# Moving three LoRA products and a weight bound into the eleventh unit of a convolution and LoRA-FFN kernel

## The chip, the cores and the metric

One Trainium2 chip, all 8 cores. Each core handles 4 of the 32 samples, with no traffic between cores. The time is that of the slowest core in device microseconds, as a median over runs.

## What is computed

```python
# x: (32, 128, 2048)
h = grouped_conv1d(x, weight, K=9, groups=4, padding=4) + (cond @ c_weight.T)[:, :, None] + bias[None, :, None]
y = h @ W_base.T + b_base                        # 2048 x 2048
z = h @ lora_A[active].T                         # 4 active experts, rank 8
alpha = softmax(log(prior) + h @ router_W[active].T + router_b)
out = x + y + sum_e alpha_e * 2.0 * (z_e @ lora_B[e].T)
```

All inputs and the output are float32, and the kernel keeps that accuracy with float16 products: each operand is scaled by a power of two taken from a bound on its rows, and split into a high and a low half. A product is then three matmuls: high by high, high by low, low by high.

## The kernel before

**Work.** Per core, the output is 2048 rows (o) by 512 columns (4 samples of 128). The 2048 rows are 16 blocks of 128, numbered from 0. The convolution fills the first third of the span, beside it the first blocks begin. The work on W_base is cut into 22 *units* (L56), numbered from 0: units 0 to 4 are blocks 0 to 4 for samples 0 and 1, units 5 to 9 the same blocks for samples 2 and 3, units 10 to 19 are blocks 5 to 14 for all samples, and units 20 and 21 are the two halves of block 15. So unit 11 is block 6, and unit 12 block 7.

**A unit on TensorE** (`unit_part`, L1084). Part 0 takes the first 8 of 16 contraction slices: for each, one matmul with the high half of W (L1103) and one with the low half (L1107). Part 1 does the other 8 slices, and part 2 takes the low half of h against the high half of W for all 16 (L1122). So a full unit is 48 matmuls of 128 x 512 into one PSUM bank, Y[0] or Y[1] by turns. Part 0 waits until VectorE has read that bank two units before (`y_free`), and parts 0 and 1 for the halves of W (`w_lo`).

**A block's weights.** SP loads 1 MB into one of 4 slots of `raw` (`load_w`). ScalarE sums each row's absolute values (L449). VectorE turns the sums (`spread_w`, L693). TensorE then makes the bound with one matmul against ones (`bound`, L1011, matmul at L1017), and every product of this kind waits for the one before it in the same bank to be taken. VectorE takes it and makes the scale (`scale_w`, L697: L625, L629, L625). ScalarE writes the high half in two pieces (`high_w`, L487), and VectorE the low half in two pieces (`low_w`, L707).

**LoRA.** The products with A and the router run beside units 7 and 8. VectorE does the softmax, and `scale_z` (L769) makes `zcat`. TensorE transposes it after unit 10 (`turn`, L1141, matmul L1144) and ScalarE copies it to `zT` (`copy_zT`, L526, instruction at L528). A *LoRA product* (`lora`, L1129, matmul L1132) is then one matmul of a block of B with `zT`, into bank b mod 3 of C. From block 3 on it waits until the add of block b - 3 has freed that bank (`l_free`). VectorE's add (`add_lora`, L728) has four pieces, one for each sample (L737), and adds to `xres`, which holds x, the bias and, from `leave`, the unit's output. `leave` (L713) makes one factor (L715) and reads the unit's bank in four pieces (L723), or two for a half unit. A block is stored by SP (`store`, L326) when both its unit and its add are done.

**Order.** Each engine runs its list in the order written, and waits are on semaphores. SP's queue has three stores, each followed by the load of x for the block 8 later, ahead of the weights of block 12. TensorE's list around the change is L1212 to L1220: unit 10, `turn`, unit 11, with the bound of block 8 between its second and third part, then products 0 to 2 (`first_loras`, L1135) and 3 to 5, then units 12 and on, each with a bound after the fourth slice. Products 6 to 8 follow unit 12, and after that one product follows each unit. VectorE's list around the change is L984 to L992: unit 10's output, `scale_w(8)`, both pieces of `low_w(8)`, add 0, unit 11's output, adds 1 and 2. The loop behind it does, for block b from 7 on, `scale_w(b + 2)`, the adds of the products issued last, `low_w(b + 2)`, `spread_w(b + 3)` and the output of block b's unit.

```python
            def lora(b):
                if b >= 3:
                    pe.wait_ge(l_free, b - 2)
...
            def first_loras():
                pe.wait_ge(zT_ready, 1)
                pe.wait_ge(b_lo, 1)
                for l in LORA_AFTER[NSPLIT]:
                    lora(l)
```

Of the kernel before, what the change touches and what calls it, by code (L numbers as in the profile page):

```python
# [68 lines left out]
def adaln_ffn(nc, xc, xr, tconv, ctx_w, cw, wt, ar, loraB, b_base, active, out):  # L69
    with ExitStack() as ctx:  # L70
# [184 lines left out]
        def sums_of(key):  # L255
            first, n = COLUMNS[key]
            bank_ = Z if B_BANK[key] == "Z" else E_
            return bank_[:, COL - NBOUND + first:COL - NBOUND + first + n]
# [9 lines left out]
        def w_half(ap, half):  # L268
            return ap[:, half * HKB * P:(half + 1) * HKB * P]
# [4 lines left out]
        def of(ts):  # L274
            return slice(ts[0] * P, ts[1] * P)
# [339 lines left out]
        def _(dve):  # L615
            step = [0]

            def link(ins):
                step[0] += 1
                ins.then_inc(dve_link, 1)  # L620
                dve.wait_ge(dve_link, step[0])

            def invert(inv, bound):

                return nc.vector.tensor_scalar(inv.bitcast(I32), bound.bitcast(I32), EXPONENT, EXPONENT,  # L625
                                               ALU.bitwise_and, ALU.bitwise_xor)

            def scale(sc, inv):
                return nc.vector.tensor_scalar(sc, inv, TOP / 2, CAP, ALU.mult, ALU.min)  # L629
# [8 lines left out]
            def take(key, inv):  # L638
                dve.wait_ge(bounded, S_AT[key])
                invert(inv, sums_of(key)).then_inc(taken, 1)  # L640
                dve.wait_ge(taken, T_AT[key])
# [55 lines left out]
            def scale_w(b):  # L697
                c = slice(b, b + 1)
                take(f"w{b}", wi[:, c])
                scale(ws[:, c], wi[:, c]).then_inc(w_scale, 1)  # L700
                dve.wait_ge(w_scale, b + 1)
                link(invert(wu[:, c], ws[:, c]))

            def low_w(b, half):
                dve.wait_ge(w_scale, b + 1)
                dve.wait_ge(w_hi, 2 * b + half + 1)
                nc.vector.scalar_tensor_tensor(out=w_half(W16[:, b % WS, 1, :], half), in0=w_half(raw[:, b % RAW, :], half),  # L707
                                               scalar=ws[:, b:b + 1], in1=w_half(W16[:, b % WS, 0, :], half),
                                               op0=ALU.mult, op1=ALU.subtract).then_inc(w_lo, 1)
# [3 lines left out]
            def leave(u):  # L713
                b, ts = UNITS[u]
                nc.vector.tensor_scalar(yinv[:, b, ts[0]:ts[1]], hu[:, ts[0]:ts[1]], wu[:, b:b + 1], 0.25, ALU.mult, ALU.mult).then_inc(y_undo, 1)  # L715
                dve.wait_ge(y_undo, u + 1)
                dve.wait_ge(biased, b + 1)
                dve.wait_ge(y_done, u + 1)
                if b in added:
                    dve.wait_ge(l_free, b + 1)  # L720
                for t in range(*ts):
                    cols = slice(t * P, (t + 1) * P)
                    ins = nc.vector.scalar_tensor_tensor(out=xres[:, b % NX, cols], in0=Y[u % 2][:, cols], scalar=yinv[:, b, t:t + 1],  # L723
                                                         in1=xres[:, b % NX, cols], op0=ALU.mult, op1=ALU.add)
                ins.then_inc(y_free, 1)
                left.add(b)

            def add_lora(b):  # L728
                if b == 0:
                    dve.wait_ge(z_ready, 2)  # L730
                dve.wait_ge(biased, b + 1)
                dve.wait_ge(l_done, b + 1)
                if b in left:
                    dve.wait_ge(y_free, LAST[b] + 1)
                for t in range(NT):
                    cols = slice(t * P, (t + 1) * P)
                    ins = nc.vector.scalar_tensor_tensor(out=xres[:, b % NX, cols], in0=C[:, b % 3, cols], scalar=linv[:, t:t + 1],  # L737
                                                         in1=xres[:, b % NX, cols], op0=ALU.mult, op1=ALU.add)
                ins.then_inc(l_free, 1)
                added.add(b)  # L740
# [243 lines left out]
            low_w(7, 1)  # L984
            leave(10)
            scale_w(8)
            low_w(8, 0)
            low_w(8, 1)
            add_lora(0)
            leave(11)  # L990
            add_lora(1)
            add_lora(2)  # L992

            for b in range(NSPLIT + 2, NOB):

# [14 lines left out]
        def _(pe):  # L1010
            def bound(key):  # L1011
                first, n = COLUMNS[key]
                pe.wait_ge(ready, R_AT[key])
                if B_PREV[key]:

                    pe.wait_ge(taken, T_AT[B_PREV[key]])
                nc.tensor.matmul(sums_of(key), ones[:, :], q4[:, :] if key == "q" else bm[:, first:first + n],  # L1017
                                 start=True, stop=True).then_inc(bounded, 1)
# [65 lines left out]
            def unit_part(u, part_, z=None, beside=None):  # L1084

                b, ts = UNITS[u]
                o = Y[u % 2][:, of(ts)]
                if part_ == 0:
                    if u == 0:
                        pe.wait_ge(ctx_left, 1)  # L1090
                        for s in range(5):
                            pe.wait_ge(h_hi[s], 1)
                    if u == NSPLIT:
                        for s in range(5, NSTEP):
                            pe.wait_ge(h_hi[s], 1)
                    if u >= 2:
                        pe.wait_ge(y_free, u - 1)
                if part_ < 2:
                    pe.wait_ge(w_lo, 2 * b + part_ + 1)
                    for kb in range(part_ * HKB, (part_ + 1) * HKB):  # L1100
                        hh = h16[:, 0, kb, ts[0]:ts[1], :].rearrange("p t c -> p (t c)")
                        w0, w1 = W16[:, b % WS, 0, kb * P:(kb + 1) * P], W16[:, b % WS, 1, kb * P:(kb + 1) * P]
                        nc.tensor.matmul(o, w0, hh, start=kb == 0, stop=False)  # L1103
                        if z:
                            next(z)
                            next(z)
                        nc.tensor.matmul(o, w1, hh, start=False, stop=False)  # L1107
                        if z:
                            next(z)
                            next(z)  # L1110
                        if beside and kb in beside:
                            beside[kb]()
                else:
                    if u == 0:
                        for s in range(5):
                            pe.wait_ge(h_lo[s], 1)
                    if u == NSPLIT:
                        for s in range(5, NSTEP):
                            pe.wait_ge(h_lo[s], 1)
                    for kb in range(KB):  # L1120
                        hl = h16[:, 1, kb, ts[0]:ts[1], :].rearrange("p t c -> p (t c)")
                        my = nc.tensor.matmul(o, W16[:, b % WS, 0, kb * P:(kb + 1) * P], hl, start=False, stop=kb == KB - 1)  # L1122
                    my.then_inc(y_done, 1)
# [5 lines left out]
# [3 lines that stand above are left out]
                nc.tensor.matmul(C[:, b % 3, :], B16[:, rows(b)], zT[:, :, :].rearrange("p t c -> p (t c)"),  # L1132
                                 start=True, stop=True).then_inc(l_done, 1)
# [7 lines that stand above are left out]
            def turn():  # L1141
                pe.wait_ge(z_ready, 1)
                for t in range(NT):
                    nc.tensor.transpose(Q[:, t * P:(t + 1) * P], zcat[:, t, :], ident[:, :]).then_inc(z_turned, 1)  # L1144
# [67 lines left out]
            unit(10)  # L1212
            turn()
            unit_part(11, 0)
            unit_part(11, 1)
            bound("w8")
            unit_part(11, 2)
            first_loras()
            for l in LORA_AFTER[NSPLIT + 1]:
                lora(l)  # L1220
            for b in range(NSPLIT + 2, NOB):
# [55 lines left out]
```

## Time and profile before

| | |
|---|---|
| Median of 3 runs | 234.49 us (233.79 to 234.81) |
| Profiled execution | 234.13 us |
| Longest span of a core in it (core 3) | 232.3 us |
| TensorE busy (core 3) | 218.2 us, 94% |
| VectorE busy | 145.4 us, 63% |
| ScalarE busy | 112.0 us, 48% |
| DMA, mean over the span | 137 GB/s |

How to read it: the span is the time from a core's first to its last instruction, and the execution's own time is a little longer than the longest span. The engines' names in the rows are PE (TensorE), PEld (its weight loads), DVE (VectorE), ACT (ScalarE), POOL (GpSimd) and SP (SyncE). A timeline gives start and duration in us, engine, line, operation, the tile written and the tiles read, and in brackets the idle time before it and what ended it. The duration of a matmul in a timeline includes its way through the array, so that consecutive ones overlap: their pace is the distance of their starts. PEclk is the granted clock of TensorE as a share of its full level.

### The profile page before, as it was taken

To read this page: it belongs to the slowest core of one execution; us is meant where nothing else is said; L and a number is where in the kernel's file an instruction comes from. 1 tells how busy PE (TensorE), PEld (TensorE's weight loads), DVE (VectorE), ACT (ScalarE), POOL (GpSimd) and SP (SyncE) were. 2 spreads that over 40 slices of the span, in tenths; PEclk is the share of its full clock that TensorE was granted. 3 is DMA by queue.
4 is the path that set the end of the run, shared out by engine and by line. 5 is a ranking of instruction groups with operands and counts; after the bars stand their busy time and mean duration, and the time that the engine had idled before them with its cause. 6 is when DMAs were issued, how large, how long until landed. Compare 5 with 4: busy or idle time off the path is not lost.

```text
span 232.3 us, 4257 instructions; the slowest of 8 cores (230.3 to 232.3 us)
## 1 busy us (share of the span) xinstructions
PE 218.2 (94%) x1662; PEld 146.2 (63%) x1662; DVE 145.4 (63%) x410; ACT 112.0 (48%) x133; POOL 17.0 (7%) x25
## 2 busy tenths in 40 slices
PE   5399999999999999999997699999999999999994
PEld 4289999898988889984442244444444444444683
DVE  5698999997999892457107475757364462822311
ACT  3585999988999951340107071708072540500000
POOL 3100379400000000000000000000000000000000
PEclk9999999999999999999999689999999999999999
DMA  6999992992755008400500437557652010101010
GB/s 132 281 331 312 311 309 69 327 280 73 213 175 206 0 0 293 164 0 3 181 0 1 135 91 273 178 129 279 229 171 101 0 45 3 48 0 45 3 68 23
DMA packets 9476, 31.83 MB, mean 137 GB/s; under 512 B 1360, under 2 KB 1872, under 8 KB 7312
## 3 DMA queue, kind: packets, MB, share of 16 engines
q1 hardware_dynamic: 9216, 30.47, 40.2%
q0 software_dynamic: 240, 1.09, 1.8%
q8 instruction: 13, 0.21, 0.4%
q14 instruction: 7, 0.06, 0.1%
HBM read 27.36 MB, written 4.19 MB: 136 GB/s over the span
## 4 chain that ended last, share of the span: by engine, by line
PE 59%; DMA 15%; DVE 8%; ACT 6%; POOL 6%; issue 4%; SPq 1%; DVEq 0%; POOLq 0%
PE Y L1103 19%; PE Y L1107 19%; PE Y L1122 17%; DMA acti<-active 5%; DMA Bsel<-loraB,bri 5%; DMA raw<-wt 3%; DMA xf<-xc 3%; POOL ARsel L423 2%; ACT junk L449 2%; DVE W L707 2%; POOL brf L429 2%; DVE xres L737 1%; PE C L1132 1%; DVE xh L670 1%; ACT W L487 1%
## 5 line engine op out<-in xcount | busy, mean ns | idle before, releaser
L1103 PE MATMUL Y<-h,W 128*128 128x256 f16 (+1 forms) x352 | 106.2, 325 | 0.2 <-DVE xres L723 0.2
L1107 PE MATMUL Y<-h,W 128*128 128x256 f16 (+1 forms) x352 | 106.1, 324 | 0.0
L487 ACT ACTIVATE W<-raw,ws 128x1024 f16<-128x1024 f32 x32 | 35.5, 1138 | 56.3 <-DVE ws L629 56.3
L1122 PE MATMUL Y<-h,W 128*128 128x256 f16 (+1 forms) x352 | 59.1, 321 | 0.0
L723 DVE SCALAR_TENSOR_TENSOR xres<-Y,yinv,xres 128x128 f32<-128x128 f32 x64 | 18.6, 345 | 50.4 <-PE Y L1122 49.9
L1103 PEld LDWEIGHTS Y<-h,W 128*128 128x128 f16 x352 | 34.7, 98 | 22.1 <-issue 1.7
L1107 PEld LDWEIGHTS Y<-h,W 128*128 128x128 f16 x352 | 34.6, 98 | 20.5 <-issue 1.3
L1122 PEld LDWEIGHTS Y<-h,W 128*128 128x128 f16 x352 | 33.8, 98 | 20.9
L707 DVE SCALAR_TENSOR_TENSOR W<-raw,ws,W 128x1024 f16<-128x1024 f32 x32 | 40.1, 1281 | 2.9 <-ACT W L487 2.8
L449 ACT ACTIVATE junk<-raw 128x2048 bf16<-128x2048 f32 x16 | 30.3, 1897 | 7.4 <-DMA raw<-wt 7.4
L1040 PE MATMUL C<-T,xh 128*128 128x128 f16 (+1 forms) x384 | 33.3, 250 | 0.2 <-ACT T L465 0.2
L1040 PEld LDWEIGHTS C<-T,xh 128*128 128x128 f16 x384 | 30.4, 100 | 2.9 <-ACT T L465 0.4
L737 DVE SCALAR_TENSOR_TENSOR xres<-C,linv,xres 128x128 f32<-128x128 f32 x64 | 17.5, 344 | 0.2
L625 DVE TENSOR_SCALAR wi<-E_ 128x1 int32<-128x1 int32 x13 | 2.0, 156 | 14.5 <-PE E_ L1017 14.5
L494 ACT ACTIVATE xres<-xres,biasT 128x512 f32<-128x512 f32 x16 | 11.1, 706 | 0.0
L449 ACT ACTIVATE junk<-xf 128x1032 bf16<-128x1032 f32 (+1 forms) x8 | 8.0, 1002 | 5.7 <-DMA xf<-xc 5.6
L473 ACT ACTIVATE xh<-xf,xs 128x1032 f16<-128x1032 f32 (+1 forms) x8 | 8.7, 1094 | 4.3 <-DVE xs L629 4.2
L1077 PE MATMUL Z<-A,h 128*128 128x72 f16 x64 | 10.7, 193 | 0.0
L1079 PE MATMUL Z<-A,h 128*128 128x36 f16 x64 | 10.7, 179 | 0.0
L670 DVE SCALAR_TENSOR_TENSOR xh<-xf,xs,xh 128x1032 f16<-128x1032 f32 (+1 forms) x9 | 10.6, 1188 | 0.1
L680 DVE SCALAR_TENSOR_TENSOR hs<-C,usc,ctxs 128x1024 f32<-128x1024 f32 (+1 forms) x9 | 10.4, 1163 | 0.0
L686 DVE TENSOR_TENSOR h<-hs,h 128x1024 f16<-128x1024 f32 (+1 forms) x9 | 9.7, 1101 | 0.0
(128 smaller groups left out, 130.6 us busy)
## 6 DMA issues: line engine op xcount, KB each, us to landing
raw<-wt SPq DMA_DIRECT2D x16, 1024.0 KB, 8.6
xres<-xr SPq DMA_DIRECT2D x16, 256.0 KB, 4.8
out<-xres SPq DMA_DIRECT2D x15, 256.0 KB, 3.0
xf<-xc SPq DMA_DIRECT2D x7, 516.0 KB, 9.7
T<-tconv SPq DMA_DIRECT2D x2, 384.0 KB, 10.0
xf<-xc SPq DMA_DIRECT2D x2, 258.0 KB, 5.2
out<-xres SPq DMA_DIRECT2D x2, 128.0 KB, 1.7
cw_sb<-cw SPq DMA_DIRECT2D x1, 144.0 KB, 3.0
```

What stands on the lines that cost most here:

```text
L449: nc.scalar.activation(junk[:, 0:n], x, ACT.Abs, accum_out=col).then_inc(x_sum, 1)
L487: nc.scalar.activation(w_half(W16[:, b % WS, 0, :], half), w_half(raw[:, b % RAW, :], half), ACT.Copy, scale=ws[:, b:b + 1]).then_inc(w_hi, 1)
L494: nc.scalar.activation(xres[:, b % NX, :], xres[:, b % NX, :], ACT.Identity, bias=biasT[:, b:b + 1]).then_inc(biased, 1)
L670: nc.vector.scalar_tensor_tensor(out=slots(xh[:, 1], XH, s), in0=slots(xf, XF, s), scalar=xs[:, xcol(s):xcol(s) + 1], in1=slots(xh[:, 0], ...
L707: nc.vector.scalar_tensor_tensor(out=w_half(W16[:, b % WS, 1, :], half), in0=w_half(raw[:, b % RAW, :], half), scalar=ws[:, b:b + 1], in1= ...
L723: ins = nc.vector.scalar_tensor_tensor(out=xres[:, b % NX, cols], in0=Y[u % 2][:, cols], scalar=yinv[:, b, t:t + 1], in1=xres[:, b % NX, c ...
L737: ins = nc.vector.scalar_tensor_tensor(out=xres[:, b % NX, cols], in0=C[:, b % 3, cols], scalar=linv[:, t:t + 1], in1=xres[:, b % NX, cols ...
L1040: mm = nc.tensor.matmul(o[:, lo:hi_, :], x[:, gi, j:j + 2 * P - 1:2], T16[:, wp, g, s * P:s * P + (hi_ - lo) * CG], start=first and gi == ...
L1077: nc.tensor.matmul(zb, h16[:, 0, kb, t, :], A16[:, kb, :], start=kb == 0, stop=False)
L1103: nc.tensor.matmul(o, w0, hh, start=kb == 0, stop=False)
L1107: nc.tensor.matmul(o, w1, hh, start=False, stop=False)
L1122: my = nc.tensor.matmul(o, W16[:, b % WS, 0, kb * P:(kb + 1) * P], hl, start=False, stop=kb == KB - 1)
```

## The change

On VectorE, adds 0, 1 and 2 now stand between `scale_w(8)` and `low_w(8)`, ahead of unit 11's output; before, add 0 stood behind `low_w(8)`, and adds 1 and 2 behind unit 11's output. On TensorE, the bound of block 8 and products 0 to 2 now stand between the first and the second part of unit 11; before, the bound stood behind the second part and the products behind the third. No instruction is added or removed, and no buffer or wait is changed.

```diff
@@ -984,12 +984,12 @@
             low_w(7, 1)
             leave(10)
             scale_w(8)
+            add_lora(0)
+            add_lora(1)
+            add_lora(2)
             low_w(8, 0)
             low_w(8, 1)
-            add_lora(0)
             leave(11)
-            add_lora(1)
-            add_lora(2)
 
             for b in range(NSPLIT + 2, NOB):
 
@@ -1212,10 +1212,10 @@
             unit(10)
             turn()
             unit_part(11, 0)
+            bound("w8")
+            first_loras()
             unit_part(11, 1)
-            bound("w8")
             unit_part(11, 2)
-            first_loras()
             for l in LORA_AFTER[NSPLIT + 1]:
                 lora(l)
             for b in range(NSPLIT + 2, NOB):
```

## Rows read from the trace of the kernel before

**Rows 1.** The page: TensorE's share, and its granted clock in 40 slices

```profile
PE 218.2 (94%) x1662; PEld 146.2 (63%) x1662; DVE 145.4 (63%) x410; ACT 112.0 (48%) x133; POOL 17.0 (7%) x25
...
PEclk9999999999999999999999689999999999999999
```

**Rows 2.** Waits of TensorE, 80 to 232 us: total, times, longest

```profile
PE C L1132 <- DVE xres L737: 3.9, 3, 1.9
```

**Rows 3.** Timeline of TensorE, core 3, 118 to 137 us

```profile
118.01 0.38 PE L1103 MATMUL Y<-h,W 128*128 128x512 f16 x1
...
121.46 0.17 PE L1017 MATMUL E_<-bm,ones 128*128 128x1 bf16 x1
...
124.94 0.81 PE L1132 MATMUL C<-zT,B 96*128 96x512 f16 x3
127.26 0.39 PE L1132 MATMUL C<-zT,B 96*128 96x512 f16 x1 [1.51 <-DVE xres L737]
...
130.62 0.61 PE L1132 MATMUL C<-zT,B 96*128 96x512 f16 x1 [0.43 <-DVE xres L737]
131.02 0.63 PE L1103 MATMUL Y<-h,W 128*128 128x512 f16 x1
...
136.02 0.38 PE L1103 MATMUL Y<-h,W 128*128 128x512 f16 x1
```

**Rows 4.** Timeline of VectorE, core 3, 84 to 150 us

```profile
121.67 0.16 DVE L625 TENSOR_SCALAR wi<-E_ 128x1 int32<-128x1 int32 x1 [5.91 <-PE E_ L1017]
...
123.69 2.48 DVE L707 SCALAR_TENSOR_TENSOR W<-raw,ws,W 128x1024 f16<-128x1024 f32 x2 [1.48 <-ACT W L487]
126.08 1.12 DVE L737 SCALAR_TENSOR_TENSOR xres<-C,linv,xres 128x128 f32<-128x128 f32 x4
...
128.42 2.15 DVE L737 SCALAR_TENSOR_TENSOR xres<-C,linv,xres 128x128 f32<-128x128 f32 x8
134.69 0.16 DVE L625 TENSOR_SCALAR wi<-E_ 128x1 int32<-128x1 int32 x1 [4.12 <-PE E_ L1017]
...
135.26 3.19 DVE L737 SCALAR_TENSOR_TENSOR xres<-C,linv,xres 128x128 f32<-128x128 f32 x12
```

**Rows 5.** Timeline, core 3: a LoRA product between two later units

```profile
154.83 0.38 PE L1132 MATMUL C<-zT,B 96*128 96x512 f16 x1
...
155.05 0.38 PE L1103 MATMUL Y<-h,W 128*128 128x512 f16 x1
```

**Rows 6.** Timeline of ScalarE, core 3, 84 to 150 us

```profile
114.75 0.58 ACT L528 COPY zT<-C 96x512 f16<-96x512 f16 x1 [10.81 <-PE C L1144]
122.05 2.19 ACT L487 ACTIVATE W<-raw,ws 128x1024 f16<-128x1024 f32 x2 [6.72 <-DVE ws L629]
```

**Rows 7.** Timeline of SP's DMA queue, core 3, 84 to 150 us

```profile
127.28 0.35 SPq L329 DMA_DIRECT2D out<-xres  x1
...
136.88 0.43 SPq L319 DMA_DIRECT2D raw<-wt  x1
```

**Rows 8.** Windows, cores 0 and 7: busy us by engine, PEclk, DMA

```profile
80.00:118.00 38.00, 38.00 (x380) 27.71 (x378) 17.46 (x54) 7.62 (x9) 0.00 (x0) 1.00 0.29 98
126.00:146.00 20.00, 17.63 (x70) 7.23 (x70) 11.80 (x42) 6.02 (x7) 0.00 (x0) 0.83 0.52 171
...
80.00:118.00 38.00, 38.00 (x382) 27.85 (x380) 17.94 (x54) 8.09 (x10) 0.00 (x0) 1.00 0.30 98
126.00:146.00 20.00, 17.20 (x66) 7.06 (x67) 11.50 (x41) 5.30 (x6) 0.00 (x0) 0.83 0.49 146
```

**Rows 9.** Spans and mean granted clocks of two cores

```profile
core 3: 232.3 us, clock 0.983
core 4: 231.4 us, clock 0.978
```

**Rows 10.** Timeline of TensorE, core 4, 124 to 135 us

```profile
131.12 0.63 PE L1103 MATMUL Y<-h,W 128*128 128x512 f16 x1
...
134.05 0.38 PE L1107 MATMUL Y<-h,W 128*128 128x512 f16 x1
```

## The prediction, made before the changed kernel was run

> **What bounds the kernel now.** I began with the page's busy shares and its strip of the span. TensorE is busy for 94% of the span, and its granted clock is full in every slice but two, a little past the middle, where it reads 6 and 8 tenths [rows 1]. So the question is what happens in those two slices. The list of TensorE's waits from 80 us on has one entry of weight: three LoRA products that waited 3.9 us in all for VectorE's L737, the line of `add_lora` [rows 2]. Next I read TensorE's timeline there, on core 3, the slowest [rows 3]. The reader is to see five things in it. The second part of unit 11 runs from 118.01 to the bound at 121.46, so 16 matmuls take 3.45 us, 0.2155 us each; the third takes as long. LoRA products 0 to 2 issue at 124.94, close together. Product 3 comes only at 127.26, and 5 at 130.62. Unit 12 starts at 131.02. And its first 12 matmuls need until 136.02, 0.43 us each, twice the pace: the lower of TensorE's two clock levels, 1.2 instead of 2.4 GHz, behind a stretch in which it mostly stood.
>
> VectorE's timeline says why [rows 4]. Products 3 to 5 write the PSUM banks of products 0 to 2, so each waits until one block's add has read its bank. VectorE gets block 8's bound at 121.67, then runs the two `low_w` pieces from 123.69, add 0 from 126.08, unit 11's output, and adds 1 and 2 from 128.42. Those three adds need products that TensorE issued only at 124.94. It is a circle: TensorE waits for adds that were late because their products and the bound came late in the unit.
>
> **The pause in numbers.** From product 0 at 124.94 to unit 12 at 131.02 are 6.08 us on core 3. Six products need 6 x 0.2155 = 1.29; one between two units in the later, even part takes 0.22, from 154.83 to 155.05 [rows 5]. So 4.79 us stand. The 12 slow matmuls take 5.00 us and would take 12 x 0.2155 + 0.03 (for the bound between them) = 2.62 at the full level, so 2.38 go to the clock.
>
> **The bound of block 8, moved.** It goes from the end of part 1 to the end of part 0, from 121.46 to about 118.0. Its wait, the bound's maxima from VectorE, was served long before: `spread_w(8)` stands ahead of unit 5's output. What it frees starts 3.45 us earlier: VectorE takes it 0.21 us after issue as now (121.46 to 121.67), at about 118.2, and starts ScalarE's two `high_w` pieces, 2.19 us now from 122.05 [rows 6], at about 118.6, to end at 120.8. On TensorE it costs what it did.
>
> **Products 0 to 2, moved into unit 11.** They cost 3 x 0.2155 = 0.65 us wherever they stand. Their wait, for zT, is now met in mid-unit, with 32 matmuls queued behind it. ScalarE's copy ends at 114.75 + 0.58 = 115.33 [rows 6] and TensorE arrives at 118.0, so 2.7 us are spare, and I take zero. An LoRA product amid an open sum in another bank is not seen before; the nearest row is the product between units at 0.22 [rows 5], the farthest the slow pace, which would add 3 x 0.21 = 0.6. I take zero extra, the row of the same instruction, and keep 0 to 0.6; nothing below zero, as its columns are the same.
>
> **The adds, moved ahead of `low_w(8)` and of unit 11's output.** Twelve pieces take 3.19 us and follow a scale by 0.57 us from its first instruction (134.69 to 135.26) [rows 4]. So they run from 118.2 + 0.6 = 118.8 to 122.0, where VectorE now stands waiting for the bound. Behind them are queued `low_w(8)`, 2.48 us, to 124.5, still 1.7 earlier than now (123.69 + 2.48 = 126.17), and unit 11's output, from 125.8, where it now stands behind add 0, which ends at 127.2. Neither is wanted before unit 13, which starts about 137.2; that cover is over 10 us, so I cost the moves at nothing. If it were gone, 3.19 us would stand on TensorE.
>
> **Products 3 to 5.** TensorE ends unit 11 at 124.94 + 0.65 = 125.6. The adds are done at about 119.9, 121.0 and 122.0, so none of the three waits; the nearest margin is some 4 us. Unit 12 starts at about 126.25, and 4.8 us are gone. **What is late next?** Block 9's bound comes after 8 matmuls, at 128.0, adds 3 to 5 run from 128.8 to 132.0, and products 6 to 8 want them at 136.6. From there the order repeats what it does now, some 7 us earlier.
>
> **SP's queue.** It moves no instruction of its own, but its stores wait for the adds. Store 0 goes from 127.28 to about 120, and behind three stores and three loads of x stands block 12's weight load, now at 136.88 [rows 7]. All of it comes some 7.4 us earlier, ahead of TensorE's own shift, and into a stretch with little traffic.
>
> **The clock.** With no pause, unit 12 follows at the full level. Evidence: from 80 to 118 us, TensorE busy for 38.00 of 38 us, the granted clock is 1.00, on the first of the eight cores as on the last, and none of the eight reads less [rows 8]. So I take the whole 2.38 back.
>
> **The sum.** Core 3 gives up 4.79 + 2.38 = 7.17 us: 232.3 goes to 225.1. The time is that of the slowest core, and core 4 (231.4) loses less to the clock [rows 9]: its slow matmuls are 7, from 131.12 to 134.05 [rows 10], so 2.93 - 1.51 = 1.42; with the same pause of 4.79 it gives up 6.21 and lands on 225.2. The slowest core thus gains 7.1. The profiled execution took 234.13 us, 1.8 more than its longest span; it lies 0.36 below the median of 234.49. Set against the median: 234.49 - 7.1 = **227.4 us**, 3.0% faster.
>
> **Rivals.** *Half the gain:* the pause goes, but the slow clock comes anyway, from something else than the pause. For it: the level fell on every core within the same stretch, and nothing here shows the kernel without the pause. Against it: [rows 8]. Time: 234.49 - 4.8 = 229.7. Chance 0.07.
>
> *It doesn't do what it says:* the adds stay late although their products are early, or the wait returns at products 6 to 8. It decides where the adds end after 125.6, that is 3.6 us later than worked out. What else add 0 waits for (the scale of z, block 0's bias and output) is long done, and adds 3 to 5 have 4.6 us. At worst all of it returns: 234.5. Chance 0.04.
>
> *Slower:* the pause is also a rest, and the stretch from 80 us to the end becomes one of 145 us with no break; if the granted clock falls in it, every later matmul pays. From unit 12's start to the end are 99 us of matmuls. At a mean granted clock of 0.83, that of 126 to 146 us on cores 0 and 7 [rows 8], they would take 99 x (1/0.83 - 1) = 20 us more: 247.7. It ends slower than before, by more than the 0.5% that I take as what a measurement of this kernel tells from no change (1.2 us), from a mean clock of 99/(99 + 8.3) = 0.92 downward. Against it: the clock is full through 38 us of unbroken work and through the strip's 16 last slices [rows 1, 8]. Chance 0.03.
>
> The Trainium skill's page "TensorE: Matmul & The Clock Gate" (Part 1, the note on a peak-current limiter) states a rule that speaks for this rival: dense matmuls on the cores of a die together make the die hold its clock below the full level for as long as the load lasts. By that rule the stretches of rows 8 would already lie below it; they read 1.00, so this trace disagrees.
>
> **How the numbers follow.** The forecast has 0.86, the rivals 0.07, 0.04 and 0.03. Faster: 0.86 + 0.07 = 0.93; the second rival is the whole of "same", 0.04; slower 0.03. Range: the low end is the lowest run, 233.79, less core 3's 7.17, less another 0.4, what the profiled execution differs from the median, since which core ends last may change: 226.2. The high end is the highest run, 234.81, less the 6.2 of core 4, plus some 0.2 of the 0.6 kept for products in mid-unit: 228.8. The rivals lie outside, 0.14 in all.
>
> **What the profile after should show.** No wait of L1132 for L737. Products 0 to 2 between two halves of unit 11, 0.22 us each, none waiting. Adds 0 to 2 in one run of twelve pieces that ends before unit 11's last matmul. Unit 12 within 1.4 us of that matmul, at 0.22 us from the first. A granted clock of 1.00 where it was 0.83. A wait for zT at product 0, for adds at product 3 or 6, or slow matmuls anywhere past 118 us would prove a step wrong; a time above 229 us means that one of the two terms did not come.

## The result and the profile after

The changed kernel takes 227.0 us (median of 8 runs, 226.41 to 227.53) against 234.25 us for the kernel before in the same set: a ratio of 0.9688, 95% interval 0.9667 to 0.9710, so 3.1% faster. Some executions run some per cent longer at a lower granted clock on some cores, as did all those of the first set of experiments below, and the ratios compare the others alone. The profiled execution took 226.54 us, its longest span is 224.7 us on core 1.

First the page of the changed kernel: TensorE's share, and its granted clock in 40 slices.

```profile
PE 213.3 (95%) x1662; PEld 144.9 (64%) x1662; DVE 145.3 (65%) x410; ACT 112.2 (50%) x133; POOL 15.2 (7%) x25
...
PEclk9679999999999999999999999999999999999999
```

The two low digits past the middle, 6 and 8 [rows 1], are gone. Those left of it lie between 5.6 and 16.9 us, while the convolution's first matmul starts at 14.64 us; the change touches nothing there, and cores 2 and 4 of the kernel before have such a stretch too (0.83 from 0 to 20 us). The list of TensorE's waits behind 80 us, which had 3.9 us for VectorE's L737 [rows 2], is empty on core 1.

Next the timeline of TensorE on core 1, from the transposes on.

```profile
113.86 0.39 PE L1144 MATMUL C<-ident,zcat 128*128 128x128 f16 x4
...
117.54 0.17 PE L1017 MATMUL E_<-bm,ones 128*128 128x1 bf16 x1
117.57 0.81 PE L1132 MATMUL C<-zT,B 96*128 96x512 f16 x3
118.22 0.38 PE L1103 MATMUL Y<-h,W 128*128 128x512 f16 x1
...
121.67 3.62 PE L1122 MATMUL Y<-h,W 128*128 128x512 f16 x16
125.12 0.81 PE L1132 MATMUL C<-zT,B 96*128 96x512 f16 x3
125.77 0.38 PE L1103 MATMUL Y<-h,W 128*128 128x512 f16 x1
125.99 0.38 PE L1107 MATMUL Y<-h,W 128*128 128x512 f16 x1
...
127.50 0.17 PE L1017 MATMUL E_<-bm,ones 128*128 128x1 bf16 x1
```

The bound of block 8 and products 0 to 2 stand in mid-unit. The products take 118.22 - 117.57 = 0.65 us, and the second part follows at its usual pace. Products 3 to 5 come as one group (x3) at 125.12, where they were three rows with idle time in brackets [rows 3], and unit 12 starts 0.65 us behind them, at 0.22 us a matmul from the first. From the transposes to unit 12 there are 11.91 us on every core but for 0.01; before, 16.56 to 16.70. On core 3 before, unit 12 started at 131.02 [rows 3] and the transposes here:

```profile
114.33 0.39 PE L1144 MATMUL C<-ident,zcat 128*128 128x128 f16 x4
```

VectorE's timeline on core 1, to be held against [rows 4]:

```profile
117.75 0.16 DVE L625 TENSOR_SCALAR wi<-E_ 128x1 int32<-128x1 int32 x1 [2.46 <-PE E_ L1017]
...
118.13 0.15 DVE L625 TENSOR_SCALAR wu<-ws 128x1 int32<-128x1 int32 x1
118.69 3.19 DVE L737 SCALAR_TENSOR_TENSOR xres<-C,linv,xres 128x128 f32<-128x128 f32 x12 [0.41 <-PE C L1132]
121.80 2.47 DVE L707 SCALAR_TENSOR_TENSOR W<-raw,ws,W 128x1024 f16<-128x1024 f32 x2
...
125.42 1.13 DVE L723 SCALAR_TENSOR_TENSOR xres<-Y,yinv,xres 128x128 f32<-128x128 f32 x4 [1.01 <-PE Y L1122]
127.71 0.16 DVE L625 TENSOR_SCALAR wi<-E_ 128x1 int32<-128x1 int32 x1 [1.16 <-PE E_ L1017]
...
128.28 3.19 DVE L737 SCALAR_TENSOR_TENSOR xres<-C,linv,xres 128x128 f32<-128x128 f32 x12
```

The twelve pieces of adds 0 to 2 run in one go and end at 121.88, 3.2 us before product 3. VectorE now idles ahead of unit 11's output and of block 9's bound, and TensorE waits for neither.

ScalarE's timeline on core 1, against [rows 6], shows the copy of zT done at 114.87, 2.7 us before product 0:

```profile
114.29 0.58 ACT L528 COPY zT<-C 96x512 f16<-96x512 f16 x1 [10.82 <-PE C L1144]
```

SP's queue on core 1, against [rows 7]: store 0, and the load of block 12's weights, 7.4 us earlier each. Of that, 0.47 us is only that core 1's transposes came at 113.86 and those of core 3 before at 114.33.

```profile
119.89 0.35 SPq L329 DMA_DIRECT2D out<-xres  x1
...
129.43 0.43 SPq L319 DMA_DIRECT2D raw<-wt  x1
```

Last, a window of core 1 over the unbroken stretch (span of the window, busy us of each engine with counts, granted clock, DMA share, GB/s):

```profile
80.00:223.00 143.00, 141.67 (x917) 79.56 (x915) 73.12 (x221) 42.79 (x48) 0.00 (x0) 1.00 0.30 99
```

And the spans and mean clocks of three cores of the changed kernel, against [rows 9]:

```profile
core 1: 224.7 us, clock 0.985
...
core 3: 223.7 us, clock 0.998
core 4: 224.4 us, clock 1.000
```

TensorE is busy for 141.67 of 143 us at a granted clock of 1.00, which the other seven cores show too.

### The profile page after: what moved, and what is told of

It reads as the page before. It is cut to its first block, busy times and chain, and to the rows that moved or that the text cites. A ratio compares the mean times of both kernels' runs of the same rounds, so it can differ in the third digit from the quotient of the medians.

```text
span 224.7 us, 4257 instructions; the slowest of 8 cores (223.1 to 224.7 us)
## 1 busy us (share of the span) xinstructions
PE 213.3 (95%) x1662; PEld 144.9 (64%) x1662; DVE 145.3 (65%) x410; ACT 112.2 (50%) x133; POOL 15.2 (7%) x25
## 4 chain that ended last, share of the span: by engine, by line
PE 93%; issue 4%; POOL 1%; DVE 0%; DVEq 0%; POOLq 0%
PE Y L1103 25%; PE Y L1107 25%; PE Y L1122 25%; PE C L1040 14%; PE C L1132 2%; PE Y L1029 1%; PE Z L1077 1%; PE C L1024 1%; POOL condb L408 1%; PE Z L1079 1%; POOL bt L394 0%; POOL zcat L397 0%; DVE xres L723 0%; DVEq L70 0%; PE C L1144 0%
## 5 line engine op out<-in xcount | busy, mean ns | idle before, releaser
L1103 PE MATMUL Y<-h,W 128*128 128x256 f16 (+1 forms) x352 | 104.7, 321 | 0.0
L1107 PE MATMUL Y<-h,W 128*128 128x256 f16 (+1 forms) x352 | 104.7, 320 | 0.0
L1122 PE MATMUL Y<-h,W 128*128 128x256 f16 (+1 forms) x352 | 59.1, 321 | 0.0
L1040 PE MATMUL C<-T,xh 128*128 128x128 f16 (+1 forms) x384 | 32.5, 246 | 0.6 <-issue 0.6
L1040 PEld LDWEIGHTS C<-T,xh 128*128 128x128 f16 x384 | 29.8, 98 | 3.0 <-issue 0.7
L737 DVE SCALAR_TENSOR_TENSOR xres<-C,linv,xres 128x128 f32<-128x128 f32 x64 | 17.4, 344 | 0.7 <-PE C L1132 0.4
L635 DVE STREAM_TRANSPOSE btT<-bt 128x32 f32<-128x32 f32 (+2 forms) x23 | 4.9, 214 | 8.3 <-ACT junk L449 8.1
```

The lines of the kernel that those rows point to most:

```text
L1040: mm = nc.tensor.matmul(o[:, lo:hi_, :], x[:, gi, j:j + 2 * P - 1:2], T16[:, wp, g, s * P:s * P + (hi_ - lo) * CG], start=first and gi == ...
```

## The experiments

Three sets of four kernels, on three chips. The first had the halves, the late bound behind `low_w(8)` and the filled pause, with the kernel before at 245.8 us; the third repeats these four, with the kernel before at 235.0 us, and their times are taken from it. The measure beside the times is the distance from the transposes to unit 12's first matmul on the cores' own timelines: what happens ahead of the transposes doesn't move it. Distances and counts of cores come from the same sets as the times.

| kernel | transposes to unit 12, us | cores with slow matmuls in unit 12 | ratio to the kernel before (95%) |
|---|---|---|---|
| before | 16.56 to 16.70 | 8 of 8 | 1 |
| changed | 11.90 to 11.91 | 0 | 0.9688 (0.9667 to 0.9710) |
| changed, once more | 11.90 to 11.91 | 0 | 0.9695 (0.9660 to 0.9729) |
| adds alone | 15.05 to 15.23 | 7 of 8 | 0.9931 (0.9888 to 0.9973) |
| products and bound alone | 15.03 to 15.21 | 6 of 8 | 0.9883 (0.9848 to 0.9919) |
| products moved, bound late, adds behind `low_w(8)` | 16.04 to 16.05 | 8 of 8 | 0.9983 (0.9949 to 1.0016) |
| pause filled | 16.51 to 16.52 | 0 | 0.9871 (0.9832 to 0.9910) |
| changed, bound late | 12.40 to 12.41 | 0 | 0.9710 (0.9670 to 0.9751) |
| changed, adds behind `low_w(8)` | 11.90 to 11.91 | 0 | 0.9684 (0.9638 to 0.9729) |
| changed, products behind the transposes | 12.75 to 12.76 | 0 | 0.9749 (0.9712 to 0.9786) |

**VectorE's half alone.**

```diff
             scale_w(8)
+            add_lora(0)
+            add_lora(1)
+            add_lora(2)
             low_w(8, 0)
             low_w(8, 1)
-            add_lora(0)
             leave(11)
-            add_lora(1)
-            add_lora(2)
```

> VectorE's half of the change alone: adds 0 to 2 ahead of low_w(8) and of unit 11's output; TensorE's order as before. Circle theory: the products still issue at the end of unit 11 (124.94 on the axis of the trace of before), so the twelve pieces run in one go from about 125.5 and end about 128.7; product 5 issues then and unit 12 starts at 129.0 to 129.2 instead of 131.02. Pause 2.8 instead of 4.79 us: 234.3 - 1.9 = 232.4 if the clock falls as before, down to 230.0 if the shorter pause leaves it up. Rival, VectorE's order is the whole cause: 227.0. Rival, the order of the products is the whole cause: 234.3, no change.

> VectorE's half of the change alone, a second time, for its time against the kernel before. Its first trace showed the three products waiting for the adds for 2.5 us in all, and unit 12 starting 4.6 us behind product 0 where it was 6.08: 1.5 us less pause. If the clock falls as before: 232.6; if it stays up on most cores: 230.5. Rival, the adds' place is the whole cause: 227.0.

Measured: 0.9931, 1.6 us off 235.0. TensorE's timeline of this kernel, core 0:

```profile
125.01 0.81 PE L1132 MATMUL C<-zT,B 96*128 96x512 f16 x3
127.16 0.39 PE L1132 MATMUL C<-zT,B 96*128 96x512 f16 x1 [1.34 <-DVE xres L737]
128.19 0.39 PE L1132 MATMUL C<-zT,B 96*128 96x512 f16 x1 [0.64 <-DVE xres L737]
129.23 0.39 PE L1132 MATMUL C<-zT,B 96*128 96x512 f16 x1 [0.64 <-DVE xres L737]
129.45 0.38 PE L1103 MATMUL Y<-h,W 128*128 128x512 f16 x1
...
129.89 0.61 PE L1103 MATMUL Y<-h,W 128*128 128x512 f16 x1
```

And VectorE's, same kernel and core, the row of the adds:

```profile
125.98 3.19 DVE L737 SCALAR_TENSOR_TENSOR xres<-C,linv,xres 128x128 f32<-128x128 f32 x12 [3.70 <-PE C L1132]
```

VectorE now stands for 3.70 us with its adds first in line, and their products come at 125.01. The three products behind them wait for one add after the other. Unit 12 comes 1.5 to 1.7 us earlier, not 4.8: the adds' place is not the whole cause. The 1.9 us first expected were too many, as add 0 follows product 0 by 0.97 us (125.01 to 125.98) where 0.56 was worked out; the last section says where that time passes.

**TensorE's half alone.**

```diff
             unit_part(11, 0)
+            bound("w8")
+            first_loras()
             unit_part(11, 1)
-            bound("w8")
             unit_part(11, 2)
-            first_loras()
```

> TensorE's half alone: bound of block 8 and products 0 to 2 between the first two parts of unit 11; VectorE's order as before. Circle theory: add 0 is done about 123.3, but adds 1 and 2 stay behind unit 11's output, which VectorE reads from 125.9 to 127.0, so they end at 128.0 and 129.1; product 3 doesn't wait, 4 and 5 do, unit 12 starts at about 129.4. Pause about 3.1 us: 232.6 if the clock falls as before, down to 230.2 if it doesn't. Rival, the products' place is the whole cause: 227.0. Rival, VectorE's order is the whole cause: 234.3.

> TensorE's half of the change alone, a second time. Its first trace showed products 4 and 5 waiting 2.8 us in all, and unit 12 some 1.6 us earlier in relation to unit 11 than before: 232.6 if the clock falls as before, 230.4 if it mostly stays up. Rival, the products' place is the whole cause: 227.0.

Measured: 0.9883, about 2.7 us (1.9 to 3.6 by the interval). TensorE's timeline of this kernel, core 3:

```profile
125.54 0.38 PE L1132 MATMUL C<-zT,B 96*128 96x512 f16 x1
128.06 0.39 PE L1132 MATMUL C<-zT,B 96*128 96x512 f16 x1 [2.14 <-DVE xres L737]
129.09 0.39 PE L1132 MATMUL C<-zT,B 96*128 96x512 f16 x1 [0.64 <-DVE xres L737]
```

And VectorE's, same kernel and core:

```profile
122.58 1.12 DVE L737 SCALAR_TENSOR_TENSOR xres<-C,linv,xres 128x128 f32<-128x128 f32 x4
...
125.84 1.13 DVE L723 SCALAR_TENSOR_TENSOR xres<-Y,yinv,xres 128x128 f32<-128x128 f32 x4 [2.00 <-PE Y L1122]
126.89 2.15 DVE L737 SCALAR_TENSOR_TENSOR xres<-C,linv,xres 128x128 f32<-128x128 f32 x8
```

Add 0 is early, product 3 doesn't wait. But VectorE then idles for 2.00 us, waiting for unit 11's last matmul, with adds 1 and 2 queued behind that wait, and products 4 and 5 wait for them. Each half takes 1.5 to 1.7 us off the distance, together they take 4.8: with one half undone, the other's waits still pass through the end of unit 11. The time gains more here than the distance, because the clock gives some back: unit 12 has some 6 slow matmuls on the mean of the eight cores, and some 9.5 in the trace of the kernel before, which at 0.2155 us each is about 0.75 us.

**The bound's early place, where the adds stand behind `low_w(8)`.** Products in mid-unit, bound where it was; VectorE's order `low_w(8)`, adds 0 to 2, `leave(11)`.

```diff
             add_lora(0)
-            leave(11)
             add_lora(1)
             add_lora(2)
+            leave(11)
...
             unit_part(11, 0)
+            first_loras()
             unit_part(11, 1)
             bound("w8")
             unit_part(11, 2)
-            first_loras()
```

> Products 0 to 2 between the first two parts of unit 11, the bound of block 8 behind the second part as before; on VectorE low_w(8), then adds 0 to 2, then unit 11's output. Tests whether the bound's early place counts where the adds are queued behind low_w(8). Circle theory: the bound comes at 122.1, low_w(8) runs from 124.4 to 126.8 (2.23 us behind the bound as now), the adds end at 127.9, 128.9 and 130.0; all three products 3 to 5 wait and unit 12 starts at about 130.2: 233.5, or down to 231 if the clock stays up. Rival, the bound's place is of no account: 227.0.

> Products moved, bound of block 8 late, adds behind low_w(8) and ahead of unit 11's output, a second time. Its first trace showed all three products waiting, 3.2 to 3.4 us in all, and unit 12 about 1 us earlier than before in relation to unit 11: 233.2 if the clock falls as before, 231.5 if it mostly stays up. Rival, the bound's place is of no account: 227.0.

Measured: 0.9983, not told from no change. Here unit 12 comes only 0.64 us earlier. TensorE's timeline, core 3:

```profile
125.89 0.39 PE L1132 MATMUL C<-zT,B 96*128 96x512 f16 x1 [2.15 <-DVE xres L737]
126.93 0.61 PE L1132 MATMUL C<-zT,B 96*128 96x512 f16 x1 [0.64 <-DVE xres L737]
127.96 0.61 PE L1132 MATMUL C<-zT,B 96*128 96x512 f16 x1 [0.43 <-DVE xres L737]
```

And VectorE's, same kernel and core:

```profile
120.31 0.16 DVE L625 TENSOR_SCALAR wi<-E_ 128x1 int32<-128x1 int32 x1 [6.56 <-PE E_ L1017]
...
122.32 2.48 DVE L707 SCALAR_TENSOR_TENSOR W<-raw,ws,W 128x1024 f16<-128x1024 f32 x2 [1.48 <-ACT W L487]
124.72 3.19 DVE L737 SCALAR_TENSOR_TENSOR xres<-C,linv,xres 128x128 f32<-128x128 f32 x12
```

All three products wait again, although products 0 to 2 came over 7 us ahead of unit 11's end: the adds stood behind `low_w(8)`, which stood behind the bound.

**The pause filled.** The order of before, with matmuls whose result nobody reads put into the pause, ahead of products 3, 4 and 5.

```diff
+            def fill(n):
+                for _ in range(n):
+                    nc.tensor.matmul(C[:, 3, :], ident[:, :], h16[:, 0, 0, :, :].rearrange("p t c -> p (t c)"), start=True, stop=True)
...
-            for l in LORA_AFTER[NSPLIT + 1]:
+            for l, n in zip(LORA_AFTER[NSPLIT + 1], (7, 9, 3)):
+                fill(n)
                 lora(l)
```

> The order of before, with 19 idle-filling matmuls of 128 x 512 whose result nobody reads, 7, 9 and 3 of them ahead of products 3, 4 and 5, so that TensorE works through most of the pause while the waits stay. It parts the two terms of the gain. Pause theory of the clock: no matmul of unit 12 runs at the slow pace, unit 12 starts at about 130.9 as before, and the slowest core gives back its clock term alone: 234.3 - 2.4 = 231.9. Rival, the clock falls there for another reason: 234.3, slow matmuls as before.

> The order of before with 19 filling matmuls in the pause, a second time. Its first trace showed no slow matmul in unit 12 and the same distance of 6.0 us from product 0 to unit 12: the slowest core gives back its clock term alone, 234.3 - 2.4 = 231.9. Rival, the clock falls for another reason: 234.3.

Measured: 0.9871, 3.0 us (2.1 to 3.9 by the interval), with 2.4 expected. TensorE's timeline of this kernel, core 3:

```profile
123.89 0.81 PE L1132 MATMUL C<-zT,B 96*128 96x512 f16 x3
124.54 1.68 PE L1143 MATMUL C<-h,ident 128*128 128x512 f16 x7
126.21 0.39 PE L1132 MATMUL C<-zT,B 96*128 96x512 f16 x1
126.44 2.11 PE L1143 MATMUL C<-h,ident 128*128 128x512 f16 x9
128.54 0.39 PE L1132 MATMUL C<-zT,B 96*128 96x512 f16 x1
...
129.80 0.38 PE L1103 MATMUL Y<-h,W 128*128 128x512 f16 x1
```

A window from 125 to 140 us, first of this kernel, core 3 (TensorE busy first, granted clock third from the end):

```profile
125.00:140.00 15.00, 15.00 (x70) 6.39 (x69) 10.97 (x38) 5.39 (x7) 0.00 (x0) 1.00 0.54 129
```

then of the kernel before, core 3:

```profile
125.00:140.00 15.00, 11.12 (x39) 4.20 (x38) 10.74 (x35) 6.06 (x7) 0.00 (x0) 0.77 0.33 96
```

The waits are as long as before, unit 12 starts only 0.17 us sooner in relation to the transposes, and no core has a slow matmul in it. So the slow clock behind the pause was the pause's doing. Filling the pause alone gave 3.0 us, of which 0.17 are the earlier start.

**The changed kernel with one edit taken back.** Four kernels on one chip, the changed one again among them.

> The changed kernel once more, as the measure for the other three of this set: 227.0, with no wait of TensorE for an add.

> The change, but with the bound of block 8 behind the second part of unit 11, where it was. On VectorE the adds stand ahead of low_w(8) but still behind the scale of block 8. Circle theory: bound at 122.1, adds from 122.9 to 126.05, product 5 would issue at 126.0: a wait of 0.1 us at most, so 227.0 to 227.2, but no margin is left. Rival, the bound's move is needed: a wait of over 0.5 us at product 5, 227.6 or more.

> The change, but with adds 0 to 2 between low_w(8) and unit 11's output. Circle theory: low_w(8) from 120.2 to 122.7, adds from 122.6 to 125.75, each a little before the product that wants its bank (125.6, 125.8, 126.0): no wait, 227.0 to 227.2. What counts is only that the adds stand ahead of unit 11's output. Rival, their place ahead of low_w(8) is needed: waits at products 3 to 5, over 227.6.

> The change, but with products 0 to 2 right behind the transposes, ahead of unit 11. It tests the wait for zT that the change moves into mid-unit and its margin of 2.7 us. Theory: ScalarE's copy ends at 115.33, the products wait from 114.55 to about 115.4, TensorE stands for 0.85 us, the clock stays up: 227.0 + 0.85 = 227.9. Rival, zT costs TensorE nothing wherever it stands: 227.0. Rival, the pause brings the clock down: 229 to 230.

The changed kernel gave 0.9695, as expected. *Adds behind `low_w(8)`* gave 0.9684 and the same distance of 11.91: the adds must stand ahead of unit 11's output (the half without that gained a third), but their place ahead of `low_w(8)` gains nothing while the bound is early. VectorE, core 3:

```profile
117.82 2.48 DVE L707 SCALAR_TENSOR_TENSOR W<-raw,ws,W 128x1024 f16<-128x1024 f32 x2 [1.48 <-ACT W L487]
120.22 3.19 DVE L737 SCALAR_TENSOR_TENSOR xres<-C,linv,xres 128x128 f32<-128x128 f32 x12
```

*Bound late* gave 0.9710, not told from the changed kernel by its time, but its trace has a wait, which I had put at 0.1 us at most. TensorE, core 3:

```profile
124.36 0.39 PE L1132 MATMUL C<-zT,B 96*128 96x512 f16 x1 [0.32 <-DVE xres L737]
```

VectorE, same kernel and core:

```profile
120.55 0.15 DVE L625 TENSOR_SCALAR wu<-ws 128x1 int32<-128x1 int32 x1
121.10 3.19 DVE L737 SCALAR_TENSOR_TENSOR xres<-C,linv,xres 128x128 f32<-128x128 f32 x12 [0.41 <-DVE wu L625]
```

Unit 12 starts 0.49 us later than in the changed kernel, at the edge of the rival's 0.5. The expectation missed because add 0 started 0.36 us later than I had worked out; of that below. So the bound's early place and the adds' place ahead of `low_w(8)` stand in for each other: one of the two is nearly enough (12.40 and 11.91), with neither most of the gain is lost (16.05).

*Products behind the transposes* gave 0.9749 and a distance of 12.75, 0.84 us more than the changed kernel, where 0.85 was expected. By the ratio that is 228.2 us (227.3 to 229.1), with 227.9 expected, and no matmul of units 11 and 12 is slow. TensorE, core 3:

```profile
113.84 0.82 PE L1132 MATMUL C<-zT,B 96*128 96x512 f16 x3 [0.67 <-ACT zT L528]
```

The wait for zT costs time where it stands too early, and none in mid-unit.

## Why the prediction was right, point by point

**The pause.** It was put at 4.79 us; the distance from the transposes to unit 12 fell from 16.69 on core 3 to 11.91, by 4.78. The circle that was read from VectorE's order holds: either half alone gives back only a third of it.

**The clock.** 2.38 us on core 3 and 1.42 on core 4 were to come back. From the transposes to the end, core 3 took 232.3 - 114.33 = 117.97 us and takes 223.7 - 112.90 = 110.80: 7.17 less, the forecast sum. Core 4 went from 231.4 - 114.42 = 116.98 to 224.4 - 113.62 = 110.78: 6.20, forecast 6.21. That the pause causes the slow matmuls was only argued from the windows; the filled pause has shown it.

**The slowest core** was not foreseen rightly: core 4 at 225.2 was to end last, and core 1 did, at 224.7. All cores now need about 110.8 us from the transposes on, so who ends last is settled ahead of the change, where the transposes come between 112.30 (core 0) and 113.86 (core 1). The latest before were core 4's, at 114.42, and that none came later than 113.86 in this execution is luck, as the change does nothing ahead of them. The forecast of 227.4 and the median of 227.0 differ by 0.4 us, of which 0.24 lie in the kernel before, whose median is 234.25 in this set and was 234.49 in the runs shown.

**The moves costed at nothing.** zT had 2.7 us to spare, as worked out. Products amid an open sum cost 0.65 us for three, nothing extra. Products 0 to 2 and block 8's bound, products 3 to 5, unit 12 and block 9's bound all came within 0.04 us of the forecast, once shifted by the 0.47 us by which core 1's transposes were earlier. Adds 0 to 2 did not: they began at 118.69, where 118.8 - 0.47 = 118.33 was worked out. The step that missed is the start of add 0 taken from the row at 135.26 [rows 4], 0.57 us behind the scale's first instruction; it was 0.94. Store 0 went with it: by the transposes it came 6.9 us earlier, where 7.4 was forecast. With over 3 us of margin the miss cost nothing here. In the kernels with the late bound and with the adds alone it did.

**The rivals.** Half the gain, with a slow clock that has another reason, is refuted by the filled pause. That the adds stay late is refuted by the timeline. The slower case, a clock that falls in the longer unbroken stretch, is refuted by the window from 80 to 223 us at 1.00. The Trainium skill ("TensorE: Matmul & The Clock Gate", Part 1, the note on a peak-current limiter) states that dense matmuls on several cores of a die hold its clock below the full level while they last. This row does not agree.

## What to carry to other kernels

Where two engines wait for each other in a ring of few buffers, find the place where the ring passes through the end of a long unit, and move the first step of both engines ahead of it together; one side alone may give a fraction. Put a product that needs a fresh operand where its operand is ready but its consumer still has time, in the middle of a long unit. Price a pause of TensorE with the slow matmuls that may follow it, and count them on the core that will end last.

## What the runs showed of the hardware that was not expected

The slow clock need not begin where the pause ends. In the adds-alone kernel, core 0 started unit 12 at the full level at 129.45 and went to the lower one at 129.89, with work in hand. Where the distance from the transposes to unit 12 is 0.49 and 0.84 us above that of the changed kernel, no core had slow matmuls in unit 12 (nor, where the 0.84 us lie ahead of unit 11, in that); with the two halves, 3.1 to 3.3 us above it, 13 of 16 cores had in the third set and 10 of 16 in the first; with the kernel before and the third set's late bound behind `low_w(8)`, 4.1 to 4.8 us above it, all 16.

Add 0 starts 0.41 us after the instruction ahead of it has ended where VectorE is otherwise free, and adds 3 to 5 start 0.04 us behind theirs. The trace of the changed kernel puts it down to the product, but the late-bound kernel has the same 0.41 with products that were issued 5 us earlier, at 115.85. What add 0 has that add 3 lacks is one more wait, for the scale of z, which was long served.

The traces also hold instructions that only wait for semaphores, and these show where the time passes. Add 0's are two, each for two semaphores. On core 1 of the changed kernel they stand at 118.15 and 118.60, 0.45 us apart, although the last of the four semaphores was there at 117.96. Add 3's are two as well, but the first is for one semaphore, and they stand 0.07 us apart, at 128.11 and 128.17. The 0.45 us are the same on all eight cores of the changed kernel, of the late-bound one, of the one with the products behind the transposes and of the adds-alone one. Where add 0 stands behind `low_w(8)`, its first waiting instruction is for one semaphore too; the two stand 0.07 us apart, and add 0 starts with no idle time. So the delay lies between two waiting instructions whose semaphores were all there, and it comes with the pair in the first one. Why that pair takes 0.45 us stays open.
